# Recurrence stretch reordered, last two attentions interleaved, and five normalisations moved from ScalarE to VectorE

### What is the reference?

```
h = x * softmax(tanh(x @ W1 + b1) @ W2 + b2)          # over an axis of length one
x = layernorm(h)
xn = layer_norm(x) * g1 + b1;  xx = xn shifted by one token
k, v, r = mix(xn, xx) @ Wk, Wv, Wr                    # 256 x 256 each
# over the tokens, per channel:
#   p = max(pp, u + k); y = (e^(pp-p) aa + e^(u+k-p) v) / (e^(pp-p) bb + e^(u+k-p))
#   pp, aa, bb are carried on with the decay w
x = x + (sigmoid(r) * y) @ Wo
xn2 = layer_norm(x) * g2 + b2
x = x + sigmoid(mix(xn2) @ Wr_ffn) * (square(relu(mix(xn2) @ Wk_ffn)) @ Wv_ffn)   # 256 -> 1024 -> 256
h = h + x
t = layernorm(h); gate = sigmoid(t @ Wg); idx = top 512 tokens by gate
q, k, v = t[idx] @ Wq, Wk, Wv                         # 16 heads of 16
o = softmax(q k^T / 4) v @ Wo
h[idx] += o * gate[idx]
```

### Which lines change?

- On TensorE the end of each lap now holds the rank counts, the third projection and key scores of two attention steps. Steps 2 to 15 of sample c stand in the next lap's recurrence, ahead of `output`. Sums, inverse sums, `head_output`, `own_values` and `query_key` now stand behind `output`, among the second norm and the first `hidden` blocks.
- On VectorE the whole recurrence stands without attention work in it; `inverse_sums` and `normalise` follow behind the second norm's statistics.
- Five scale-and-shift passes of 8 tiles (pooling weight, first norm, residual, second norm, router tokens) go from ScalarE activations to VectorE `tensor_scalar`.
- The tail takes two samples, c = 2 and a = 3, and interleaves steps 2 to 15 of sample 2 with the front part of sample 3.
- Probabilities of samples 0 and 1 go in part to the half of HXS that is not in use, those of samples 2 and 3 to VR. The load of x for sample 3 waits until the value products of sample 0 are done. The rank counts go to PO in place of a PA bank, and `OUTA` is EE in place of MA.
- The first lap's recurrence exponentials start between the first projections.

The diff, cut to its core (the tails' and the first lap's other parts and the new waits are left out where "..." stands):

```diff
@@ -180,7 +180,7 @@
         HID = VR[:, :, :, :].rearrange("p a c t -> p (a c t)").rearrange("p (f t) -> p f t", t=TQ)
         VTN = KB[:, :, :].rearrange("p a t -> p (a t)").rearrange("p (t c) -> p t c", c=C)
         DXN, MIXK, MIXV, MIXR = MA, MB, EB, XN[:, :, 0:T]
-        OUTA = MA[:, 0, :].rearrange("p (t c) -> p t c", c=C)
+        OUTA = EE[:, :].rearrange("p (t c) -> p t c", c=C)
         VT = VR[:, 0, :, :].rearrange("p a t -> p (a t)").rearrange("p (t c) -> p t c", c=C)
         E1, E2 = MB[:, 0, :], MB[:, 1, :]
         XT = XN[:, :, 1:T + 1]
...
@@ -189,13 +189,16 @@
         STAGE = PR[:, 0, 0, :].rearrange("p (m c) -> p m c", m=4)
-        SLOTS = [PR[:, 0, :, :], PR[:, 1, :, :], AT[:, :, :],
-                 SEL[:, :, :].rearrange("p t c -> p (t c)").rearrange("p (i n) -> p i n", n=CAP)]
-
-        MHL = OT[0:H // 2, 2:4, :].bitcast(F32R)
-
-        RWIDE = [PR[:, n, :, :].rearrange("p a n -> p (a n)").rearrange("p (g t w) -> p g t w", g=2, t=KT)
-                 for n in range(2)]
+        XS = [HXS[:, n, :, :].rearrange("p t c -> p (t c)").rearrange("p (m i n) -> p m i n", m=2, n=CAP)
+              for n in range(2)]
+        LATE = [VR[:, i, c, :].rearrange("p (i n) -> p i n", n=CAP) for i in range(2) for c in range(CH)]
+        SLOTS = [[PR[:, 0, :, :], PR[:, 1, :, :], XS[(a + 1) % 2][:, 0], XS[(a + 1) % 2][:, 1]] for a in range(2)]
+        SLOTS += [LATE, LATE]
+
+        MHL = [OT[0:H // 2, 2:4, :].bitcast(F32R)] * 3
+        MHL.append(EB[0:H // 2, 0, :].rearrange("p (i n) -> p i n", n=CAP).bitcast(F32R))
+
+        RWIDE = [wide.rearrange("p (g t w) -> p g t w", g=2, t=KT) for wide in GT]
         kept_d = nc.dram_tensor("kept_d", [CAP, C + 2], F32, kind="Internal").ap()
...
@@ -352,24 +356,27 @@
                 if n >= 2:
                     eng.wait_ge(s_z[0], upto(n - 2, s_z, NT))
+                if n >= 3:
+                    eng.wait_ge(s_pv[0], upto(n - 2, s_pv, 0))
                 sp.dma_start(HXS[:, n % 2, :, :], x[n * T:n * T + T, :].rearrange("(t p) c -> p t c", p=P))\
                   .then_inc(s_x[n % 2][0], 16)
-            def kept(a, c):
+            def kept_rows(a):
                 eng.wait_ge(s_scat[0], upto(a, s_scat, 16 * NT))
-                rows = kept_d.rearrange("(t p) c -> p t c", p=P)
-                if c is not None:
-                    eng.wait_ge(s_pv[0], upto(c, s_pv, 16))
-                sp.dma_start(SEL[:, :, :], rows[:, :, 0:C]).then_inc(s_sel[0], 16)
+                sp.dma_start(SEL[:, :, :], kept_d.rearrange("(t p) c -> p t c", p=P)[:, :, 0:C])\
+                  .then_inc(s_sel[0], 16)
+
+            def kept_gates(a, c):
                 if c is not None:
                     eng.wait_ge(s_add[0], upto(c, s_add, 16 * KT))
-                sp.dma_start(SELG[:, :, :], rows[:, :, C:C + 2]).then_inc(s_selg[0], 16)
+                sp.dma_start(SELG[:, :, :], kept_d.rearrange("(t p) c -> p t c", p=P)[:, :, C:C + 2])\
+                  .then_inc(s_selg[0], 16)
             def max_rows(a, half):
                 eng.wait_ge(s_ml[0], upto(a, s_ml, half + 1))
-                sp.dma_start(max_d[half], MHL.bitcast(F32)).then_inc(s_mw[0], 16)
+                sp.dma_start(max_d[half], MHL[a].bitcast(F32)).then_inc(s_mw[0], 16)
                 eng.wait_ge(s_mw[0], upto(a, s_mw, 16 * (half + 1)))
                 for odd in range(2):
                     at = 64 * odd + 3 * DH
...
@@ -462,10 +472,10 @@
                 power(b, RS2[:, n * q:n * q + n], VE2[:, n * q:n * q + n], n, s_ve2, q + 1, s_rs2)
             def iteration(b, a, c, n):
+                second_norm(b, 0)
+                second_norm(b, 1)
                 if c is not None:
                     scatter_add(c)
-                second_norm(b, 0)
-                second_norm(b, 1)
                 third_norm(b, 0)
                 if n is not None:
                     first_norm(n)
...
@@ -761,33 +767,42 @@
             def iteration(b, a, c, n):
                 if c is not None:
-                    attend(c, range(8, 16))
+                    attend(c, range(2, 13))
+                if a is not None:
+                    kept(a)
+                if c is not None:
+                    attend(c, range(13, 16))
+                output(b)
+                if c is not None:
                     values(c, NG * KT - 1)
                     sums(c)
-                if a is not None:
-                    kept(a)
-                if c is not None:
-                    inverse_sums(c)
-                    head_output(c)
+                norm2(b, 0)
                 if a is not None:
                     own_values(a, 0)
                     own_values(a, 1)
                     query_key(a, 0)
-                output(b)
+                norm2(b, 1)
                 if a is not None:
                     query_key(a, 1)
+                hidden(b, 0)
+                if c is not None:
+                    inverse_sums(c)
+                if a is not None:
                     eng.wait_ge(s_stk[0], 1)
-                norm2(b, 0)
-                if a is not None:
                     stack(a, 0)
-                norm2(b, 1)
-                for f in range(3):
-                    if a is not None:
-                        stack(a, f + 1)
-                    hidden(b, f)
+                hidden(b, 1)
+                if a is not None:
+                    stack(a, 1)
+                if c is not None:
+                    head_output(c)
+                hidden(b, 2)
+                if a is not None:
+                    stack(a, 2)
                 for f in range(3, 8):
                     some_scores(a, 3 * (f - 3) // 2, 3 * (f - 2) // 2)
                     hidden(b, f)
+                    if a is not None and f == 3:
+                        stack(a, 3)
                 some_scores(a, 7, 8)
                 for i in range(4):
                     ffn_gate(b, i)
...
@@ -819,45 +834,57 @@
                 gate_rows(b)
                 if n is not None:
                     project(n, "v", range(3, 4))
-                    project(n, "r")
-                counts = rank_clear(b)
-                if a is None:
-                    for s in range(NT):
-                        rank_counts(b, counts, s)
-                else:
-                    for step in range(NT // 2):
-                        attend(a, (step,))
-                        rank_counts(b, counts, 2 * step)
-                        rank_counts(b, counts, 2 * step + 1)
-                    attend(a, range(4, 8))
-                    if n is None:
-                        attend(a, range(8, 16))
-                        finish(a)
-
-            def tail(a):
+                rank_clear(b)
+                for i in range(NT // 2):
+                    if n is not None and i < 2:
+                        project(n, "r", range(i, i + 1))
+                    if a is not None and i >= 2:
+                        key_scores(a, i - 2)
+                    rank_counts(b, 2 * i)
+                    rank_counts(b, 2 * i + 1)
+                if a is not None:
+                    values(a, 0)
+                if n is not None:
+                    project(n, "r", range(2, 4))
+            def tail(c, a):
+                attend(c, range(2, 10))
                 kept(a)
+                attend(c, (10,))
                 query_key(a, 0)
+                attend(c, (11,))
                 query_key(a, 1)
+                attend(c, (12,))
+                for i in range(3):
+                    stack(a, i)
+                    query_scores(a, 2 * i)
+                    query_scores(a, 2 * i + 1)
+                    attend(c, (13 + i,))
+                values(c, NG * KT - 1)
+                some_scores(a, 6, 8)
+                stack(a, 3)
+                sums(c)
+                some_scores(a, 8, 10)
+                inverse_sums(c)
                 own_values(a, 0)
                 own_values(a, 1)
-                for i in range(4):
-                    stack(a, i)
-                for i in range(16):
-                    query_scores(a, i)
+                some_scores(a, 10, 12)
+                head_output(c)
+                some_scores(a, 12, 16)
                 maxima_rows(a, 0)
-                for i in range(16, 22):
-                    query_scores(a, i)
+                some_scores(a, 16, 22)
                 for step in range(5):
                     key_scores(a, step)
-                    for i in range(22 + 2 * step, 24 + 2 * step):
-                        query_scores(a, i)
+                    some_scores(a, 22 + 2 * step, 24 + 2 * step)
                     if step:
                         values(a, step - 1)
                 key_scores(a, 5)
                 maxima_rows(a, 1)
                 values(a, 4)
                 attend(a, range(6, 16))
-                finish(a)
+                values(a, NG * KT - 1)
+                sums(a)
+                inverse_sums(a)
+                head_output(a)
```

(240 more changed lines are left out.)

84 lines of the change are left out of this document (31 added, 53 removed).

### What did one profiled run look like?

The page is one execution under the profiler, slowest core; times in us unless marked ns, Lnnn a source line. Parts: engine busy times, 40 slices in busy tenths (PEclk is TensorE's granted clock), DMA queues, the critical chain, the costliest instruction groups (busy, mean ns, idle before and its releaser), DMA issues.

```text
span 1067.0 us, 9524 instructions
## 1 busy us (share of the span) xinstructions
PE 810.5 (76%) x3428; PEld 438.4 (41%) x3428; DVE 585.1 (55%) x934; ACT 527.1 (49%) x735; POOL 111.2 (10%) x103
## 2 busy tenths in 40 slices
PE   3640699880599878956899888956799896887785
PEld 2310465630446535411655636411655563252223
DVE  1459614479855557572665576573665765017511
ACT  3344376343476262667265353678265335832381
POOL 0100001015000010130300010040200001220002
PEclk8685699895789889965889989975889997995588
DMA  7000000011000000100100000000100000110001
GB/s 281 0 0 1 0 1 20 1 59 40 1 1 1 22 1 22 41 21 20 20 0 1 3 21 22 2 21 0 34 7 1 22 1 25 39 20 1 3 3 20
DMA packets 19805, 21.24 MB, mean 20 GB/s; under 512 B 4269, under 2 KB 17319, under 8 KB 19504
## 3 DMA queue, kind: packets, MB, share of 16 engines
q1 hardware_dynamic: 15920, 16.42, 4.8%
q0 software_dynamic: 3840, 4.22, 2.3%
HBM read 11.96 MB, written 10.78 MB: 21 GB/s over the span
## 4 chain that ended last, share of the span: by engine, by line
PE 51%; DVE 20%; ACT 17%; issue 10%; POOL 1%; DMA 1%; SPq 0%; DVEq 0%; ACTq 0%; POOLq 0%
PE PA L607 9%; PE PA L573 7%; PE PA L619 7%; DVE NM L1479 4%; PE PO L710 3%; PE PC L741 3%; PE PA L597 3%; PE PA L584 3%; PE PC L675 3%; PE PC L640 2%; PE PC L695 2%; ACT PR L1055 2%; PE PC L664 2%; ACT KB L884 2%; ACT SEL L1055 1%
## 5 line engine op out<-in xcount | busy, mean ns | idle before, releaser
L1479 DVE TENSOR_REDUCE NM<-PC 128x2 f32<-128x1024 f32 x128 | 151.4, 1217 | 101.9 <-PE PC L675 101.8
L607 PE MATMUL PA<-MA,WKF 128*128 128x512 f32 x256 | 138.8, 678 | 0.5 <-ACT V L1000 0.5
L619 PE MATMUL PA<-WVF,VR 128*128 128x256 f32 x512 | 119.7, 389 | 5.2 <-ACT VR L1002 5.2
L619 PEld LDWEIGHTS PA<-WVF,VR 128*128 128x128 f32 x512 | 97.5, 194 | 27.1 <-issue 7.0
L695 PE MATMUL PC<-QS,KS 64*128 64x512 f32 x256 | 69.8, 576 | 47.7 <-ACT PR L1055 34.2
L675 PE MATMUL PC<-KS,QS 64*128 64x512 f32 x256 | 68.0, 557 | 24.3 <-DVE NM L1479 20.2
L695 PEld LDWEIGHTS PC<-QS,KS 64*128 64x128 f32 x256 | 27.1, 218 | 119.4 <-ACT PR L1055 68.8
L607 PEld LDWEIGHTS PA<-MA,WKF 128*128 128x128 f32 x256 | 49.4, 210 | 59.7 <-issue 55.5
L422 POOL TENSOR_TENSOR RS<-VE,HALF 128x4 f32<-128x4 f32 x16 | 16.2, 1014 | 545.3 <-DVE VE L1425 394.4
L1055 ACT ACTIVATE PR<-PC 128x1024 f32<-128x1024 f32 x64 | 62.4, 1029 | 19.6 <-PE PC L695 19.6
L1000 ACT ACTIVATE V<-PA 128x512 f32<-128x512 f32 x64 | 37.9, 592 | 62.9 <-PE PA L607 62.8
(11 more groups left out here) (175 smaller groups left out, 1429.4 us busy)
## 6 DMA issues: line engine op xcount, KB each, us to landing
HXS<-in_x SPq DMA_DIRECT2D x4, 1024.0 KB, 5.5
out_tokens<-XA SPq DMA_DIRECT2D x8, 512.0 KB, 2.9
SEL<-kept_d SPq DMA_DIRECT2D x4, 512.0 KB, 3.6
WKF<-in_w_kf SPq DMA_DIRECT2D x1, 1024.0 KB, 7.4
WVF<-in_w_vf SPq DMA_DIRECT2D x1, 1024.0 KB, 9.3
WK<-in_w_k SPq DMA_DIRECT2D x2, 256.0 KB, 7.0
WV<-in_w_v SPq DMA_DIRECT2D x2, 256.0 KB, 7.2
WO<-in_w_o SPq DMA_DIRECT2D x1, 512.0 KB, 9.9
```

What stands on the lines that cost most here:

```text
L607: m = pe.matmul(dst, WKF[:, c, P * block:P * block + P], MA[:, c, TQ * q:TQ * q + TQ], start=c == 0, stop=c == CH - 1)
L619: m = pe.matmul(dst[:, C * j:C * j + C], HID[:, f, P * t:P * t + P], WVF[:, f, :], start=f == 0, stop=f == NF - 1)
L1479: dve.tensor_reduce(NM[:, t, 2 * j:2 * j + 2], src, AX.X, ALU.max, negate=True).then_inc(s_nm[0], 1)
```

### How fast was the old version?

| | |
|---|---|
| median of 3 runs | 1068.25 us (1067.52 to 1068.31) |
| the profiled execution's own time | 1068.82 us |
| its span | 1067.0 us |
| TensorE (PE) busy | 810.5 us, 76% |
| VectorE (DVE) busy | 585.1 us, 55% |
| ScalarE (ACT) busy | 527.1 us, 49% |
| GpSimd (POOL) busy | 111.2 us, 10% |
| chain that ended last | PE 51%, DVE 20%, ACT 17%, issue 10% |
| mean granted TensorE clock | 0.837 |

### Faster or slower?

The edit saved 1.7% of the run time.

The changed kernel takes 1050.05 us (median of 4 runs, 1048.96 to 1051.51), beside 1068.28 us for the kernel before on the same occasion: ratio 0.9832, 95% interval 0.9815 to 0.9849. That is 18 us faster, where 58 were forecast, and just above the range of 985 to 1045.

The account below looks back on a forecast made before the run. The prediction took the recurrence in laps 2 and 3 to be bound by VectorE's order. Gains of 28 (recurrence, net), 16 (passes) and 14 us (tail) summed to 58 us, giving about 1010 us, range 985 to 1045.

Parts of the forecast that it names:

- The recurrence falls from 82 to about 58 us: Recurrence of laps 2 and 3: with the attention's sums out of VectorE's list, about 58 us, 24 us less in each lap.
- Fourteen attention steps need 47 us of TensorE and fit.: Recurrence ahead of the output product: fourteen steps need about 47 us of TensorE at the low clock, just inside the 55.
- 18 us of TensorE work follows the output product: Behind the output product: 18 us of work, 8 absorbed in the second norm's waits, 10 given back per lap.
- The scale-and-shift passes on VectorE: Norm passes moved from ScalarE, with fewer exponentials beside the ranks: 4 us gained per lap, 16 us in all.
- The end gains 14 us by the interleaving.: Tail, 122 us from 944.83 us: sample 3's kept rows some 24 us earlier, part lost to interleaving older steps, 14 us gained.
- The strongest way to the other side: Output held until 75 us into the recurrence, full 18 us paid per lap, maxima delayed, tail gains nothing: about 1080 us.

### Why was the prediction wrong?

The forecast was 1010 us, in a range of 985 to 1045; the kernel took 1050.05. The main cause of the outcome is this: the change freed 53.6 us in the recurrences of laps 2 and 3, where TensorE was idle for a third of the time, but 19 us of TensorE work per lap came to stand behind the recurrence, in the stretch up to the first product of the feed-forward gate, where TensorE was already busy 41.43 of 43.12 us. That gave back 22.5 and 24.2 us. The end of the kernel, reordered in the same change, lost 17.7 us more.

The direction was right, with 0.91 on faster, but in part by luck. The recurrences and the give-back of laps 2 and 3 and the end, as measured, add up to a loss of 10.8 us. The kernel is faster by parts that the forecast had at another size or not at all: 38.4 us from the gate product to the cast of the ranks, where it had 16, and 8.0 us up to the end of the first recurrence, less 15.8 us of losses in laps 0 and 1. Of the 19.8 us between the spans, 15.4 lie in lap 0, which has no attention work. The 8.0 us fit the recurrence exponentials of the first lap, which now start between the first projections; this was not tried alone, and the passes alone did not bring them (114.0 us up to that point, against 113.2 before).

- **The recurrence falls from 82 to about 58 us, since VectorE's list no longer waits for the older attention's sums.** Right, and the gain was larger than forecast: 82.5 to 55.6 and 81.5 to 54.8 us. With this reordering alone in the kernel before, on VectorE and ScalarE, the recurrences fell to 59.4 and 60.1 us, so the wait was the cause.
- **Fourteen attention steps need 47 us of TensorE and fit.** They fit, but 47 us was too much. In lap 2 all that TensorE did in the recurrence kept it busy 37.86 us in 55.63; the key scores and value products took 33.3 us of that, with 4.1 us more of them behind its end, and the output product started 3.0 us behind the end. The 47 us came from a stretch at a granted clock of 0.53, where four steps had kept TensorE busy 13.37 us, while the new recurrence ran at 0.80. It was also less of a change than the lists suggest: 48 key-score matmuls, four to a step, already ran between the ranks and the recurrence's end in the kernel before, and 54 do now. With the key scores of eleven steps doubled there, 4.6 us more busy time in lap 2, the recurrences grew by 1.3 and 0.6 us and the time stayed at 1049.81 us.
- **18 us of TensorE work follows the output product, and 8 of them are absorbed in the second norm's waits, so 10 are given back per lap.** This is the step that failed. The work was sized well, 19.1 us by busy times. Nothing was absorbed, and 22.5 and 24.2 us were given back. In the kernel before, TensorE was busy 16.78 us of 18.47 around the second norm, and 24.65 of 24.65 in the first hidden blocks. The waits that I saw on other engines were already filled by the younger attention's products. With the value, query and key products done twice in that place, 10.3 us more TensorE work per lap made the stretch 10.2 us longer, and the time 1066.96 us. Nor does it hang on TensorE's new order: with VectorE's and ScalarE's order alone changed, the stretch grew from 43.1 to 60.6 us in lap 2, and the two laps together won 5.0 us only. The forecast also left out lap 1, where the younger attention's products moved the same way: TensorE's busy time there rose by 9.0 us and the stretch by 11.6.
- **The scale-and-shift passes on VectorE, with fewer exponentials beside the ranks, win 4 us per lap, 16 us.** The passes did not. Alone in the kernel before they took it to 1067.33 us (ratio 0.9989, 0.9975 to 1.0002), which is no clear gain. Four tiles take 1.38 us on VectorE against 2.08 on ScalarE, but from the gate product to the ranks that won 6.2 us in lap 0 only and cost 1.2, 2.7 and 1.9 us in laps 1 to 3, where they stand among the score maxima. The changed kernel gained 38.4 us in those stretches, and TensorE's busy time in them fell by 33.8. In lap 2 it was 9.8 us, with 9.1 us less TensorE work: key scores and value products of the first attention steps and half of the third projection went over the ranks into the recurrence. How much of the 38.4 us each part of the change brought was not tried apart.
- **The end gains 14 us by the interleaving.** Wrong by sign: it lost 17.7. With the end alone put back in series the kernel took 1040.73 us, 9.3 less than with it, so the interleaving costs about 10 us. The exponentials of two attention steps more now fall behind the last ranks (61 passes against 57), about 4.1 us at 1.03 us each (worked out, not tried alone); some 4 us are left unexplained. I had counted TensorE's idle time in the maxima (25.32 busy of 36) as room for the other sample, and left out that each product needs a pair of PSUM banks. There are two, and the other sample's products hold them until VectorE or ScalarE has read them. In the trace TensorE waits for them, but that is the smaller part: up to the turning of sample 3's first maxima the same 352 matmuls took 97.9 us interleaved and 87.0 in series, 4.2 us of the difference idle time and 6.7 us busy time, at a granted clock of 0.78 against 0.83. Why the clock was lower was not tested.
- **The strongest way to the other side was fourteen steps that hold the output back, 18 us per lap paid in full, and an end that gains nothing, about 1080 us.** The work was paid in full, the passes did cost time among the maxima (up to 2.7 us a lap), and the end did worse than nothing. Only the first part failed to come.

The Trainium skill, in Perfetto Trace Analysis, section "Optimization Strategy", says that interleaving regimes with different most-contended engines may improve a kernel. The recurrence agrees with it (in lap 2 VectorE busy 46.95 of 55.63 us, TensorE idle for a third of the stretch, and the attention steps beside it held the output product back by 3.0 us only); the two samples at the end did not gain by it, with 97.9 us against 87.0 for the same products.

On the passes, the Trainium skill's page VectorE: DVE Perf Modes, section "The perf-mode tier table", puts float32 `tensor_scalar` from SBUF in the double-rate mode and float32 `tensor_tensor` in the single-rate one. The trace agrees, with 0.69 us beside 1.22 us for 128x1024 elements in the recurrence. A faster instruction did not make a faster kernel here.

### What carries over to other kernels?

When a change moves work out of one engine's idle time, look up the busy share of that same engine in the stretch that will receive it. Here it was busy 41.43 of 43.12 us, and 19.1 us more work made the stretch 22.5 us longer; at 60.53 of 65.63 us, 10.3 us more made it 10.2 us longer, whatever the waits of the other engines looked like. Before interleaving two chains, count what they share besides engines, such as the PSUM banks and who empties them, and compare the granted clock and the busy time of the same products in both orders. A large reordering is best judged by cutting both traces at the same events and adding up the stages, since here 98 us of gains and 78 us of losses hid behind one difference of 20.

### What did the runs show of the hardware?

The granted clock moved with how the same work was spread. At the end, the same 352 matmuls, up to the turning of sample 3's first maxima, ran at 0.78 interleaved and at 0.83 in series, 79.41 against 72.70 us of busy time. Behind that point it was the other way round, 0.79 against 0.74, and 59.05 against 61.74 us for the same 296 matmuls; over the whole end the clocks were 0.78 and 0.79. A row of two key-score matmuls lasted 0.80 us in the interleaved stretch and 0.50 us at the full clock.

With eleven steps' key scores doubled in the recurrence, the clock there rose from 0.80 to 0.83, and 44 more matmuls cost 4.6 us of busy time. Most of that small price is not the clock: at the full clock a row of four of these matmuls lasts 0.73 us and one of eight 1.20 us, so that an added one costs 0.12 us, where a row of two lasts 0.50.
